# Low words of the expert weights moved from the gate stage to under the first expert tiles

## The chip, the cores and the metric

The kernel runs on 1 core of one Trainium2 chip. The metric is the device time of one execution in microseconds (us); lower is better. TensorE (PE) does the matrix products, PEld is its weight load, VectorE is DVE, ScalarE is ACT, GpSimd is POOL, SyncE is SP. SP issues the plain transfers, POOL the indirect ones.

## What is computed

A layer on 2500 tokens of width 512: a graph step, a linear attention, and a mixture of experts. Only the last concerns the change:

```
x  = x + gnn(layernorm(x)) + mix(layernorm(x))
xf = layernorm(x)
probs  = softmax(xf @ gate_w + router_gamma)          # 8 experts
rw, sel = top_k(probs, 2)
eo[e]  = xf @ expert_w[e] + expert_b[e]
out    = x + sum over the two chosen e of rw * (gam[e] * eo[e] + bet[e])
```

Only the two experts that a token chose are computed for it: the tokens are sorted by expert into tiles of 128 rows.

## The kernel before

Every product in 32-bit floats is made from two words: a high word (ScalarE copies the float into the format that TensorE reads, fp32r) and a low word (VectorE subtracts the high word from the float), and then three products, high by high, high by low, low by high (`three`, L772). So each weight matrix needs, for each of its four blocks of 128 rows, one ScalarE copy and one VectorE subtraction of 128x512. The 8 experts have 32 such blocks; they lie in the tile `We`, with high and low words side by side. A raw block is loaded into the place of its own low word or of a buffer that came free.

The part of the program that the change touches runs like this.

**Gate stage**, 20 token tiles of 128 rows (i = 0 to 19). VectorE adds the two branches (`x_part`, L1376, eight tiles ahead) and takes the statistics; POOL takes the power -0.5 (L573) for four tiles at a time, VectorE makes the bias from it (`nb_part`, L1392), ScalarE normalises into a buffer of eight tiles in `G` (`zf`, L734, three tiles ahead), TensorE transposes (`z_tr`, L959, two tiles ahead), ScalarE takes the high part (L744), VectorE the low part (`t_lo`, L1396), and TensorE multiplies by the gate matrix (`gate_i`, L943). High parts, low parts and transposes have two buffers each, so tile i + 2 waits for tile i. Every four tiles ScalarE copies a row of gate results out (`gate_out`, L725). SP stores the normalised tokens, four tiles at a time (L462).

Between these stand the expert words. `hi_x(n)` (L719) on ScalarE waits for the load of its expert and makes a high word; `lo_x(n)` (L1371) on VectorE waits for that high word and makes the low one. n counts blocks in the order of experts `XO` = 0, 4, 5, 1, 2, 3, 6, 7. From i = 8 on each gate tile has two of each, 24 in all. SP loads experts 0 and 4 at the start of the stage, the next five once the last `x_part` is done (since they land in buffers that hold the branches), and the last, into `G`, when the normalised tokens are stored (L454 to L471).

**Router**: VectorE turns the gate results into probabilities (ScalarE does the exponential, L752, and then the last 8 high words), ranks, counts, positions, the expert of every tile (`ecol`) and the list of tokens (`toks`, L1492). After `toks` VectorE makes the last 8 low words (L1493) and then the weights of the results.

**Expert tiles**, NSL = 47 of them, a fixed number. POOL gathers 128 token rows per tile once `toks` is there (L581), four buffers; TensorE transposes them (`e_tr`, L989, one tile ahead), ScalarE takes the high part (L759), VectorE the low part (`e_lo`, L1518, one tile ahead), TensorE makes the 12 products (`e_mul`, L992) with the weights at an address that it loads from `ecol`, VectorE copies the result out (`e_copy`, L1524), POOL scatters it (L589). Before the first `e_mul`, TensorE waits until all 32 low words are made (L1002). A result bank is used again four tiles later, a copy's buffer three tiles later.

In the before kernel an expert with no token has no tile, so tile i may belong to any expert from 0 up.

Of the kernel before, what the change touches and what calls it, by code (L numbers as in the profile page):

```python
# [9 lines left out]
ALU = mybir.AluOpType  # L10
# [5 lines left out]
NT = 20  # L16
NPAD = NT * P
D = 512
KC = D // P
# [13 lines left out]
NX = 8  # L33
# [9 lines left out]
SELF, WQ, WK, WV, WO, WX = 16, 17, 18, 19, 20, 21  # L43
# [78 lines left out]
def build(nc, x, src, dst, et, w_all, b_all, gam_col, bet_col, insT, gate, rmod, gamw, betw, out,  # L122
          hh_d, ht_d, xn_d, tab_d):
    with ExitStack() as ctx:
# [96 lines left out]
        def raw_x(c, n=1):  # L221
            T, o = (xf[:, :, :, :], 0) if c < 20 else (umf, 20) if c < 28 else (gf4, 28)
            return T[:, c - o:c - o + n, 1, :] if n > 1 else T[:, c - o, 1, :]

        rt = fts[:, 0:15 * NX].rearrange("p (a b) -> p a b", b=NX)
# [90 lines left out]

        S = sem
        XO = (0, 4, 5, 1, 2, 3, 6, 7)
        gate_bank = (0, 1, 2, 3, 7)
        wsrc = w_all.rearrange("m (k p) n -> (m k) p n", p=P)  # L320
        tab_pt = tab_d.rearrange("(p t) c -> p t c", p=P)
# [10 lines left out]
        def wait(eng, name, v):  # L332
            if v > 0:
                eng.wait_ge(S(name), v)
# [19 lines left out]
        def _(sp):  # L354
# [99 lines left out]
            def load_x(e):  # L454
                sp.dma_start(raw_x(KC * e, KC),
                             w_all[WX + e].rearrange("(k p) n -> p k n", p=P)).then_inc(S(f"ld{e}"), 16)

            for e in XO[:2]:
                load_x(e)
            for g in range(NT // 4):  # L460
# [3 lines left out]
                if g == 2:  # L464
                    sp.wait_ge(S("f_x1"), NT)
                    for e in XO[2:7]:
                        load_x(e)
            sp.wait_ge(S("f_tr"), NT)
            sp.wait_ge(S("f_st0"), 16 * 3)
            sp.wait_ge(S("f_st1"), 16 * 2)  # L470
            load_x(XO[7])  # L471

# [121 lines left out]
        def _(act):  # L594
            ch = Chain(act, "act_ch")
# [120 lines left out]
            def hi_x(n):  # L716
                c = KC * XO[n // KC] + n % KC
                act.wait_ge(S(f"ld{c // KC}"), 16)
                act.activation(We[:, c, 0, :], raw_x(c), ACT.Copy).then_inc(S("w_hi"), 1)  # L719

            def gate_out(g):
                act.wait_ge(S("f_gt"), 4 * g + 4)
                if g >= 3:
                    act.wait_ge(S("f_gl"), g - 2)
                act.activation(HS[0:NX, g % 3, :], psb[gate_bank[g]][0:NX, :], ACT.Copy).then_inc(S("f_lt"), 1)  # L725

            def zf(i):
                if i % 4 == 0:
                    act.wait_ge(S("f_nb"), i // 4 + 1)
                if i >= 8:  # L730
                    act.wait_ge(S("f_tr"), i - 7)
                    if i % 4 == 0:
                        act.wait_ge(S(f"f_st{i // 4 % 2}"), 16 * (i // 8))
                act.activation(G[:, i % 8, :], at(i), ACT.Identity, bias=nb[:, i:i + 1], scale=rs[:, i:i + 1]).then_inc(S("f_z"), 1)  # L734
# [3 lines left out]
            for i in range(NT):  # L738
                if i + 3 < NT:
                    zf(i + 3)  # L740
                act.wait_ge(S("f_tr"), i + 1)
                if i >= 2:
                    act.wait_ge(S("f_gt"), i - 1)
                act.activation(sph[:, i % 2, :], psb[4 + i % 2][:], ACT.Copy).then_inc(S("f_hi"), 1)  # L744
                if i % 4 == 1 and i > 4:
                    gate_out(i // 4 - 1)
                if i >= 8:
                    hi_x(2 * (i - 8))
                    hi_x(2 * (i - 8) + 1)
            gate_out(NT // 4 - 1)  # L750
            act.wait_ge(S("f_lg"), 1)
            act.activation(r_ex, r_tmp, ACT.Exp).then_inc(S("f_ex"), 1)  # L752
            for c in range(2 * (NT - 8), NX * KC):
                hi_x(c)

            for i in range(NSL):
                act.wait_ge(S("e_tr"), i + 1)
# [13 lines left out]
        def _(pe):  # L771
            def three(ps, lh, ll, rh, rl, first=True):  # L772
                for k in range(KC):
                    a = pe.matmul(ps, lh(k), rh(k), start=first and k == 0, stop=False)  # L774
                    a = pe.matmul(ps, lh(k), rl(k), start=False, stop=False)  # L775
                    a = pe.matmul(ps, ll(k), rh(k), start=False, stop=k == KC - 1)  # L776
                return a
# [161 lines left out]
            def cut4(T, u):  # L939
                return lambda k: T[:, u % 2, k * P:(k + 1) * P]  # L940
# [44 lines left out]
            def e_tr(i):  # L985
                pe.wait_ge(*token_row(i))
                wait(pe, "e_lo", i - 1)
                for k in range(KC):
                    a = pe.transpose(psb[4 + i % 2][:, k * P:(k + 1) * P], HS[:, i % 4, k * P:(k + 1) * P], ident[:])  # L989
                a.then_inc(S("e_tr"), 1)  # L990

            def e_mul(i):  # L992
                col = pe.value_load(ecol[0:1, i:i + 1], min_val=0, max_val=(NX - 1) * KC * 2 * D)
                pe.wait_ge(S("e_lo"), i + 1)
                wait(pe, "e_cp", i - 3)
                wf = We[:, :, :, :].rearrange("p c h d -> p (c h d)")
                three(psb[i % 4][:], cut4(sph, i), cut4(spl, i),
                      lambda k: wf[:, bass.ds(col + 2 * k * D, D)],
                      lambda k: wf[:, bass.ds(col + (2 * k + 1) * D, D)]).then_inc(S("e_pe"), 1)

            e_tr(0)
            pe.wait_ge(S("w_lo"), KC * (WX + NX))  # L1002
            for i in range(NSL):
                if i + 1 < NSL:
                    e_tr(i + 1)
                e_mul(i)
# [22 lines left out]
        def _(dve):  # L1029
            ch = Chain(dve, "dve_ch")  # L1030
# [335 lines left out]
            dve.wait_ge(S("st_ad"), NP)  # L1366

            def lo_x(n):
                c = KC * XO[n // KC] + n % KC
                dve.wait_ge(S("w_hi"), KC * WX + n + 1)  # L1370
                dve.tensor_tensor(We[:, c, 1, :], raw_x(c), We[:, c, 0, :].bitcast(F32),  # L1371
                                  ALU.subtract).then_inc(S("w_lo"), 1)

            def x_part(i):

                dve.scalar_tensor_tensor(at(i), at(i), 0.0, zmix(i), ALU.max, ALU.add).then_inc(S("f_x1"), 1)  # L1376
                if i % 4:
                    dve.wait_ge(S("f_x1"), i)
                    dve.bn_stats(stn[:, i % 4 - 1, :], at(i - 1))
                if i % 4 == 3:  # L1380
                    dve.wait_ge(S("f_x1"), i + 1)
                    ch(dve.bn_stats(stn[:, 3, :], at(i)))
                    for t in range(i - 3, i + 1):
                        a = dve.bn_aggr(mv[:, t, :], stn[:, t % 4, :])
                    ch(a)
                    q = slice(i - 3, i + 1)
                    dve.tensor_scalar(ve[:, q], mv[:, q, 1], EPS, None, ALU.add).then_inc(S("f_ve"), 1)

            def nb_part(g):
                q = slice(4 * g, 4 * g + 4)  # L1390
                dve.wait_ge(S("f_rs"), g + 1)
                dve.scalar_tensor_tensor(nb[:, q], mv[:, q, 0], -1.0, rs[:, q], ALU.mult, ALU.mult).then_inc(S("f_nb"), 1)  # L1392

            def t_lo(i):
                dve.wait_ge(S("f_hi"), i + 1)
                dve.tensor_tensor(spl[:, i % 2, :], psb[4 + i % 2][:], sph[:, i % 2, :].bitcast(F32),  # L1396
                                  ALU.subtract).then_inc(S("f_lo"), 1)
# [7 lines left out]
            for i in range(NT):  # L1405
                if i % 4 == 0 and 4 <= i <= 12:
                    nb_part(i // 4 + 1)
                if i + 8 < NT:
                    x_part(i + 8)
                t_lo(i)  # L1410
                if i >= 8:
                    lo_x(2 * (i - 8))
                    lo_x(2 * (i - 8) + 1)

            dve.wait_ge(S("f_gl"), NT // 4)
            lg = r_tmp
# [22 lines left out]
            ri = rt[:, 2, :].bitcast(I32)  # L1439
            dve.wait_ge(S("f_pre"), 1)  # L1440
            ch(dve.tensor_scalar(ri, psb[5][:, 32:32 + NX], float(P - 1), None, ALU.add))
            ch(dve.tensor_scalar(ri, ri, 7, None, ALU.arith_shift_right))
            ch(dve.tensor_copy(rt[:, 3, :], ri))
            ch(dve.tensor_tensor_scan(rt[:, 4, :], rt[:, 3, :], rt[:, 3, :], 0.0, ALU.add, ALU.max))
            ch(dve.tensor_tensor(rt[:, 3, :], rt[:, 4, :], rt[:, 3, :], ALU.subtract))
            ch(dve.scalar_tensor_tensor(rt[:, 5, :], rt[:, 3, :], float(P), psb[5][:, 0:NX], ALU.mult, ALU.add))
# [43 lines left out]
            r_tok = r_pos[:, 2 * NT:2 * NT + NSL]  # L1490
            ch(dve.tensor_scalar(r_tok, listed[:, 0, 0], float(NPAD // 2), None, ALU.add))
            dve.tensor_tensor(toks, listed[:, 1, 0], r_tok, ALU.add).then_inc(S("toks"), 1)  # L1492
            for c in range(2 * (NT - 8), NX * KC):  # L1493
                lo_x(c)

            dve.wait_ge(S("e_col"), 1)
            ch(dve.tensor_tensor(by_t(r_ex), by_t(r_ex), rg[:, NX:2 * NX].unsqueeze(1).to_broadcast([P, NT, NX]), ALU.mult))
# [18 lines left out]
            def e_lo(i):  # L1516
                dve.wait_ge(S("e_hi"), i + 1)
                dve.tensor_tensor(spl[:, i % 2, :], psb[4 + i % 2][:], sph[:, i % 2, :].bitcast(F32),  # L1518
                                  ALU.subtract).then_inc(S("e_lo"), 1)

            def e_copy(i):
                dve.wait_ge(S("e_pe"), i + 1)
                wait(dve, f"y_out{i % 3}", 16 * (i // 3))
                dve.tensor_copy(eo[i % 3], psb[i % 4][:]).then_inc(S("e_cp"), 1)  # L1524
# [3 lines left out]
            for i in range(NSL):  # L1528
                if i + 1 < NSL:
                    e_lo(i + 1)  # L1530
                e_copy(i)

            for i in range(2 * NT):
# [47 lines left out]
```

## Time and profile before

| | us |
|---|---|
| median of 3 runs (2201.44 to 2204.99) | 2204.32 |
| the profiled execution, its own time | 2207.67 |
| its span, first to last instruction | 2205.8 |
| TensorE busy (share of the span) | 2009.3 (91%) |
| VectorE busy | 1776.4 (81%) |
| POOL busy | 1357.0 (62%) |
| ScalarE busy | 733.7 (33%) |
| granted TensorE clock, mean | 0.960 |

A granted clock of 1.00 is 2.4 GHz, 0.50 is 1.2 GHz. A row of the timeline has the start in us from the span's start, the duration, the engine, the line, the operation, the tiles written and read, the shapes, and how many instructions it merges. In square brackets stands the idle time of the engine in front of it and what ended it. Rows of one engine can overlap, since an instruction starts before the one ahead of it has drained. So the cost of one in a sequence is the distance of two starts.

### The profile page before, as it was taken

Reading aid. Unit: us, or ns where it says so; the run is one execution under the profiler, and the core shown is the slowest. Engines: PE = TensorE matmul, PEld = TensorE weight load, DVE = VectorE, ACT = ScalarE, POOL = GpSimd, SP = SyncE. Lnnn points to the kernel's source line nnn. Section 1 sums busy time; section 2 is a strip of 40 time slices with the busy share of each in tenths; the row PEclk is TensorE's granted clock in tenths of the full one; section 3 lists DMA queues with packets and bytes.
Section 4 is the critical chain, followed back from the end, with each engine's and each line's share of the span. In section 5 each row is a group of like instructions: output and inputs, shape, how many; then the busy total and the mean of one; then the engine's idle time right before and its main releaser. Section 6 shows DMA issues by size and latency. Waiting matters only on the chain.

```text
span 2205.8 us, 29291 instructions
## 1 busy us (share of the span) xinstructions
PE 2009.3 (91%) x9264; PEld 1556.4 (71%) x9264; DVE 1776.4 (81%) x3579; ACT 733.7 (33%) x1027; POOL 1357.0 (62%) x1205
## 2 busy tenths in 40 slices
PE   5999899999999999999999968988879998648997
PEld 4878777777778888788888746666657777536882
DVE  5698988898888888788888878777889999785447
ACT  3200000000003333333333356566667776451110
POOL 1006777777717777777777778777787776005650
PEclk9999999999999999999999989999999999868995
DMA  5523222222117777787778787776666667344548
GB/s 209 183 106 120 97 100 92 87 73 92 54 43 239 248 241 231 239 245 240 234 250 243 225 233 241 230 215 211 185 207 213 207 214 176 113 155 134 163 146 291
DMA packets 175632, 398.51 MB, mean 181 GB/s; under 512 B 35752, under 2 KB 36136, under 8 KB 175480
## 3 DMA queue, kind: packets, MB, share of 16 engines
q0 software_dynamic: 77776, 220.47, 35.1%
q1 hardware_dynamic: 97704, 176.16, 22.5%
q8 instruction: 77, 1.26, 0.2%
q14 instruction: 75, 0.61, 0.1%
HBM read 283.99 MB, written 112.53 MB: 180 GB/s over the span
## 4 chain that ended last, share of the span: by engine, by line
PE 68%; DVE 17%; DMA 4%; POOL 4%; issue 4%; ACT 2%; DVEq 1%; SPq 0%; ACTq 0%; POOLq 0%
PE ps L774 16%; PE ps L776 16%; PE ps L775 16%; PE ps L804 6%; PE ps L805 5%; PE ps L796 4%; POOL G L567 2%; DVE Gr L1178 2%; POOL xb L567 2%; DVE HS L1169 2%; PE ps L862 1%; DVE G L1101 1%; DVE xTl L1178 1%; DMA G<-h_heads,tbl 1%; PE ps L989 1%
## 5 line engine op out<-in xcount | busy, mean ns | idle before, releaser
L774 PE MATMUL ps<-Wh,xTh 128*128 128x512 f32 x1600 | 643.9, 402 | 16.9 <-DVE Wl L346 10.4
L775 PE MATMUL ps<-Wl,xTh 128*128 128x512 f32 x1600 | 630.0, 394 | 0.0
L776 PE MATMUL ps<-Wh,xTl 128*128 128x512 f32 x1600 | 629.8, 394 | 0.0
L567 POOL DMA_INDIRECT G<-h_heads,tbl x366 | 457.7, 1251 | 212.9 <-issue 119.1
L542 POOL DMA_INDIRECT table_scratch<-msg x333 | 331.4, 995 | 220.9 <-DVE msg L1108 119.6
L612 ACT ACTIVATE spp<-G 128x1024 fp32r<-128x1024 f32 x232 | 245.4, 1059 | 430.8 <-PE ps L805 223.4
L774 PEld LDWEIGHTS ps<-Wh,xTh 128*128 128x128 f32 x1600 | 303.7, 190 | 86.6 <-DVE Wl L346 11.2
L776 PEld LDWEIGHTS ps<-Wh,xTl 128*128 128x128 f32 x1600 | 303.2, 189 | 65.7
L775 PEld LDWEIGHTS ps<-Wl,xTh 128*128 128x128 f32 x1600 | 303.6, 190 | 62.8
L1169 DVE TENSOR_TENSOR HS<-ps,brd 128x512 f32<-128x512 f32 x320 | 220.6, 689 | 157.2 <-PE ps L776 146.8
L1184 DVE TENSOR_TENSOR acc<-ps,acc 128x512 f32 x372 | 255.0, 686 | 69.9 <-PE ps L805 60.6
L567 POOL DMA_INDIRECT G<-h_tails,tbl x210 | 256.1, 1219 | 68.6 <-issue 57.6
L1178 DVE TENSOR_TENSOR Gr<-G,spp 128x1024 fp32r<-128x1024 f32 x232 | 283.1, 1220 | 13.7 <-ACT spp L612 13.3
L804 PE MATMUL ps<-spp,ohr 128*128 128x512 f32 x548 | 226.0, 412 | 38.6 <-DVE Gr L1178 26.3
L342 ACT ACTIVATE Wh<-Wraw 128x512 fp32r<-128x512 f32 x80 | 49.8, 624 | 564.1 <-DMA Wraw<-in_w_all 444.7
L567 POOL DMA_INDIRECT xb<-h_tails,tbl x162 | 194.1, 1198 | 52.3 <-issue 45.0
L805 PE MATMUL ps<-Gr,ohr 128*128 128x512 f32 x464 | 183.7, 396 | 0.0
L804 PEld LDWEIGHTS ps<-spp,ohr 128*128 128x128 f32 x548 | 103.8, 190 | 76.9 <-DVE Gr L1178 37.0
L796 PE MATMUL ps<-G 128*128 128x372 f16 x666 | 121.1, 322 | 0.1
L1175 DVE TENSOR_TENSOR ohr<-iotaf,tbl 128x256 fp32r<-128x256 f32 x274 | 116.2, 424 | 0.0
L1122 DVE TENSOR_SCALAR G<-G 128x128 f16<-128x128 f16 x333 | 112.6, 338 | 0.0
L804 PE MATMUL ps<-xTh,xTl 128*128 128x512 f32 x196 | 83.8, 428 | 28.3 <-DVE Gr L1178 18.7
(291 smaller groups left out, 2927.4 us busy)
## 6 DMA issues: line engine op xcount, KB each, us to landing
h_heads<-HS SPq DMA_DIRECT2D x160, 256.0 KB, 2.0
h_tails<-HS SPq DMA_DIRECT2D x160, 256.0 KB, 3.7
Wraw<-in_w_all SPq DMA_DIRECT2D x84, 256.0 KB, 4.0
xb<-xn_scratch SPq DMA_DIRECT2D x60, 256.0 KB, 4.3
G<-h_heads SPq DMA_DIRECT2D x40, 256.0 KB, 4.5
xb<-in_betw SPq DMA_DIRECT2D x32, 256.0 KB, 4.5
G<-h_heads,tbl POOLq DMA_INDIRECT x366, 4.6
table_scratch<-msg POOLq DMA_INDIRECT x333
```

What stands on the lines that cost most here:

```text
L542: pool.indirect_dma_start(out=tab_d, out_offset=bass.IndirectOffsetOnAxis(ap=adr[:, c:c + 1], axis=0), in_=pay[:, c, :], in_offset=None).t ...
L567: pool.indirect_dma_start(out=raw(st)[:, j, :], out_offset=None, in_=hh_d if st < SH else ht_d, in_offset=bass.IndirectOffsetOnAxis(ap=tbl ...
L612: act.activation(high(st), raw(st), ACT.Copy).then_inc(S("st_hi"), 1)
L774: a = pe.matmul(ps, lh(k), rh(k), start=first and k == 0, stop=False)
L775: a = pe.matmul(ps, lh(k), rl(k), start=False, stop=False)
L776: a = pe.matmul(ps, ll(k), rh(k), start=False, stop=k == KC - 1)
L796: a = pe.matmul(psb[5 + j][:, 0:TH], so_p[:, c % SO, j, :], so_t[:, c % SO, :], start=c == 0, stop=c == EC - 1)
L804: pe.matmul(ps, hot(st)[:, j, :], high(st)[:, j, :], start=j == 0, stop=False)
L805: a = pe.matmul(ps, hot(st)[:, j, :], low(st)[:, j, :], start=False, stop=j == 1)
L1169: dve.tensor_tensor(to, psb[i % HB][:], brd[:, q % 2, :], ALU.add).then_inc(S("h_ev"), 1)
L1178: dve.tensor_tensor(low(st), raw(st), high(st).bitcast(F32), ALU.subtract).then_inc(S("st_lo"), 1)
L1184: dve.tensor_tensor(acc[:, bass.ds(col, D)], pair_bank(st)[:], acc[:, bass.ds(col, D)], ALU.add).then_inc(S("st_ad"), 1)
```

## The change

Four edits. The router counts at least one tile for every expert, so tile i belongs to an expert no higher than i. The low words go in an order of their own, `LO` = 0, 4, 1, 2, 3, 5, 6, 7. Gate tiles have one high and one low word each from i = 12 on, 8 in all; ScalarE makes the other 24 high words after the exponential, VectorE makes 8 low words after `toks` (those of experts 1 and 2) and the last 16 (of 3, 5, 6, 7) three to a round of the tile loop, between `e_lo(i + 1)` and `e_copy(i)`. TensorE's one wait for all low words is replaced by a wait in each of the first 8 tiles, for the experts up to the tile's number.

```diff
+        LO = (0, 4, 1, 2, 3, 5, 6, 7)
+        LATE = 4 * KC
...
-                if i >= 8:
-                    hi_x(2 * (i - 8))
-                    hi_x(2 * (i - 8) + 1)
+                if i >= NT - 2 * KC:
+                    hi_x(i - NT + 2 * KC)
             gate_out(NT // 4 - 1)
             act.wait_ge(S("f_lg"), 1)
             act.activation(r_ex, r_tmp, ACT.Exp).then_inc(S("f_ex"), 1)
-            for c in range(2 * (NT - 8), NX * KC):
-                hi_x(c)
+            for n in range(2 * KC, NX * KC):
+                hi_x(n)
...
                 pe.wait_ge(S("e_lo"), i + 1)
+                if i < NX:
+                    pe.wait_ge(S("w_lo"), KC * (WX + 1 + max(LO.index(e) for e in range(i + 1))))
...
-            pe.wait_ge(S("w_lo"), KC * (WX + NX))
...
             def lo_x(n):
-                c = KC * XO[n // KC] + n % KC
-                dve.wait_ge(S("w_hi"), KC * WX + n + 1)
+                e, k = LO[n // KC], n % KC
+                c = KC * e + k
+                dve.wait_ge(S("w_hi"), KC * (WX + XO.index(e)) + k + 1)
...
-                if i >= 8:
-                    lo_x(2 * (i - 8))
-                    lo_x(2 * (i - 8) + 1)
+                if i >= NT - 2 * KC:
+                    lo_x(i - NT + 2 * KC)
...
-            ch(dve.tensor_copy(rt[:, 3, :], ri))
+            ch(dve.tensor_scalar(rt[:, 3, :], ri, 1, None, ALU.max))
...
-            for c in range(2 * (NT - 8), NX * KC):
-                lo_x(c)
+            for n in range(2 * KC, LATE):
+                lo_x(n)
...
             for i in range(NSL):
                 if i + 1 < NSL:
                     e_lo(i + 1)
+                for n in range(LATE + 3 * i, min(LATE + 3 * i + 3, NX * KC)):
+                    lo_x(n)
                 e_copy(i)
```

## Rows read from the trace of the kernel before

**Rows 1.** Windows: busy us (count) by engine; then PEclk, DMA share, GB/s.

```profile
1918.00:1937.00 19.00, 11.16 (x135) 9.74 (x134) 17.81 (x40) 16.05 (x28) 2.01 (x2) 1.00 0.30 112
1937.00:1962.00 25.00, 16.72 (x167) 14.61 (x165) 20.33 (x40) 17.65 (x33) 1.01 (x1) 0.80 0.80 295
1962.00:1991.00 29.00, 5.96 (x44) 3.82 (x44) 25.79 (x91) 4.60 (x9) 0.00 (x0) 0.50 0.12 36
2004.00:2147.00 143.00, 143.00 (x716) 118.23 (x715) 62.16 (x90) 26.91 (x45) 84.18 (x86) 1.00 0.49 157
```

**Rows 2.** Timeline of VectorE in the gate stage.

```profile
1923.16 0.68 DVE L1396 TENSOR_TENSOR spl<-ps,sph 128x512 fp32r<-128x512 f32 x1
...
1929.16 0.16 DVE L1392 SCALAR_TENSOR_TENSOR nb<-mv,rs 128x4 f32<-128x4 f32 x1 [0.53 <-POOL rs L573]
...
1929.84 0.68 DVE L1396 TENSOR_TENSOR spl<-ps,sph 128x512 fp32r<-128x512 f32 x1
1930.44 1.28 DVE L1371 TENSOR_TENSOR We<-xf,We 128x512 fp32r<-128x512 f32 x2
...
1941.92 0.69 DVE L1396 TENSOR_TENSOR spl<-ps,sph 128x512 fp32r<-128x512 f32 x1
...
1946.13 0.69 DVE L1396 TENSOR_TENSOR spl<-ps,sph 128x512 fp32r<-128x512 f32 x1 [0.41 <-ACT sph L744]
...
1958.89 0.69 DVE L1396 TENSOR_TENSOR spl<-ps,sph 128x512 fp32r<-128x512 f32 x1
...
1961.64 0.32 DVE L1417 TENSOR_TENSOR brd<-ps,rg 128x160 f32<-128x160 f32 x1 [0.86 <-PE ps L951]
```

**Rows 3.** Timeline of ScalarE in the gate stage.

```profile
1925.42 0.60 ACT L744 ACTIVATE sph<-ps 128x512 fp32r<-128x512 f32 x1 [0.49 <-PE ps L776]
...
1943.76 1.15 ACT L719 ACTIVATE We<-UM 128x512 fp32r<-128x512 f32 x2 [5.06 <-DMA UM<-in_w_all]
1944.82 0.80 ACT L734 ACTIVATE G<-acc,nb,rs 128x512 f32<-128x512 f32 x1
1945.52 0.57 ACT L744 ACTIVATE sph<-ps 128x512 fp32r<-128x512 f32 x1
1946.00 0.57 ACT L725 ACTIVATE HS<-ps 8x512 f32<-8x512 f32 x1
1946.47 1.13 ACT L719 ACTIVATE We<-UM 128x512 fp32r<-128x512 f32 x2
```

**Rows 4.** Timeline of SP's queue: load of expert 5.

```profile
1938.35 0.37 SPq L455 DMA_DIRECT2D UM<-in_w_all  x1
```

**Rows 5.** Timeline of TensorE: transposes of the gate stage, a product of expert tile 3.

```profile
1915.52 1.06 PE L959 MATMUL ps<-ident,G 128*128 128x128 f32 x4
...
1917.65 0.71 PE L959 MATMUL ps<-ident,G 128*128 128x128 f32 x4
...
1940.87 1.09 PE L959 MATMUL ps<-ident,G 128*128 128x128 f32 x4 [2.87 <-DVE spl L1396]
...
2010.47 0.48 PE L774 MATMUL ps<-We,sph 128*128 x1
```

**Rows 6.** Timeline of VectorE from the token list into the tiles.

```profile
1991.32 2.49 DVE L1371 TENSOR_TENSOR We<-UM,We 128x512 fp32r<-128x512 f32 x4
...
1997.96 0.69 DVE L1518 TENSOR_TENSOR spl<-ps,sph 128x512 fp32r<-128x512 f32 x1
...
2007.10 0.69 DVE L1524 COPY Wraw<-ps 128x512 f32<-128x512 f32 x1 [1.46 <-PE ps L776]
2008.17 0.69 DVE L1518 TENSOR_TENSOR spl<-ps,sph 128x512 fp32r<-128x512 f32 x1 [0.38 <-ACT sph L759]
```

**Rows 7.** Timeline of ScalarE: high part of expert tile 0.

```profile
1997.08 0.60 ACT L759 ACTIVATE sph<-ps 128x512 fp32r<-128x512 f32 x1 [28.32 <-PE ps L989]
```

**Rows 8.** Timeline of POOL: a gather beside low words, one in the tile stage.

```profile
1993.80 1.43 POOL L581 DMA_INDIRECT HS<-xn_scratch,fts  x1 [0.30 <-issue]
...
2014.18 0.97 POOL L581 DMA_INDIRECT HS<-xn_scratch,fts  x1 [0.92 <-PE ps L989]
```

## The prediction

> **What bounds the kernel now.** I read the windows first, to see which engine is full in which stretch [rows 1]. The columns after the stretch are its length, the busy time of PE, PEld, DVE, ACT and POOL with counts, the granted clock, the DMA share and GB/s. The change touches only the last quarter of the program: the gate stage (from about 1912 to 1962 us), the router (1962 to 1991) and the 47 expert tiles (1999 to 2148). In the gate stage TensorE is busy for 16.72 of 25 us while VectorE has 20.33; in the router VectorE has 25.79 of 29; in the tile stage TensorE is busy for all 143.00 of 143 us and VectorE for only 62.16 [rows 1]. So the low words of the expert weights stand in two stretches where VectorE sets the pace and could stand in one where it is idle for more than half.
>
> Next, VectorE in order of time [rows 2]. The low part of gate tile 8 (t_lo, L1396) starts at 1929.84; the first pair of expert low words follows at 1930.44, and the low part of tile 12 starts only at 1941.92. That of the last tile, 19, starts at 1958.89, and the router's first operation at 1961.64. The reader is to see that no idle time stands before the rows up to 1941.92: here VectorE's own work is the pace.
>
> Then ScalarE [rows 3]: after the high part of tile 12 it wants the first high word of expert 5 and waits 5.06 us for its load ("<-DMA UM"). Then it goes without a gap: tile 13's z, high part, gate row, two expert high words, next z. Its pace, not VectorE's, holds the second half of the gate stage; VectorE waits there for sph (0.41 us before the row at 1946.13) [rows 2].
>
> TensorE in the gate stage [rows 5] has idle time in front of each tile, so it is the bound only when its clock is down.
>
> **The change, part by part.** The high and low words of experts go from two per gate tile from tile 8 on to one per gate tile from tile 12 on.
>
> (a) *Tiles 8 to 11.* Eight low words leave VectorE there. Two take 1.28 us as one row, but the spacing of their starts is about 0.60 each (each row overlaps the next), so 8 x 0.60 = 4.8 us. Given back: nb_part of the last group will have no low words in front of it, so it waits for POOL's power as the group before it did, 0.53 us [rows 2]. Net 4.27: tile 12's low part starts at 1941.92 - 4.27 = 1937.65. ScalarE also loses eight high words there, but it isn't the pace, so these count zero. Their cover is the 0.49 us and more that it waits each tile for TensorE or VectorE [rows 3].
>
> (b) *Tiles 12 to 19.* Before, 1958.89 - 1941.92 = 16.97 us. The load wait of 5.06 us goes completely: the eight words still made here are of experts 0 and 4, loaded at the start of the stage, and expert 5's are asked for only after the exponential, about 1952, by when a load now issued near 1935 (that of before was issued at 1938.35, after the last x_part, and ended the wait at 1943.76 [rows 3, 4]) has landed. ScalarE's pace then comes from the spacing of its starts [rows 3]: z 0.70 (1944.82 to 1945.52), high part 0.48, gate row 0.47, two expert words 1.06 (1943.76 to 1944.82), so one 0.53. The z of tile 16 starts at about 1937.77 (0.1 us or so behind nb). Tile 13 takes 0.70 + 0.48 + 0.47 + 0.53 = 2.18, each of tiles 14 to 16 takes 1.71 (2.24 with two words). From tile 17 on there is no z and the pace is the loop of two buffers: a low part's start to the high part two tiles on is 1925.42 - 1923.16 = 2.26 us, high part to low part 0.61 (1945.52 to 1946.13) [rows 2, 3]. High parts: tile 14 at 1937.77 + 2.18 + 0.70 = 1940.65, tile 15 at 1942.36, tile 16 at 1944.07, tile 17 at 1942.36 + 0.61 + 2.26 = 1945.23, tile 18 at 1946.94, tile 19 at 1945.23 + 2.87 = 1948.10; low part of tile 19 at 1948.71. That is 10.2 us earlier than 1958.89, of which 5.9 are from this part. VectorE carries 1.2 us per tile here, so it isn't the pace. The rest of the stage, 1958.89 to 1961.64, is unchanged.
>
> I take off 0.4 us for a spell at half clock. At the full level nothing here waits for TensorE's rate; at half, z transposes and gate products of a tile take 2.13 us together (1915.52 to 1917.65, with no idle time) [rows 5] against ScalarE's 1.71, so each such tile loses 0.42; I take one tile. Ends: 0 and the whole of rival 1.
>
> (c) *Router.* ScalarE makes 24 high words there instead of 8: 24 x 0.53 = 12.7 us beside VectorE's 29, no term. The last expert's load lands earlier as well. max instead of a cast (L1443) costs the same row. Zero; the cover is ScalarE's 4.60 busy of 29 [rows 1].
>
> (d) *At the token gather.* Both kernels make eight low words after toks (24 to 31 before, those of experts 1 and 2 after), 4 to a row of 2.49 us [rows 6]. The first e_lo starts at 1997.96, 0.28 us after ScalarE's 1997.08 + 0.60 [rows 6, 7]: gather and low words end together, and stay so. Zero. The one wait for all of w_lo on TensorE was met when VectorE came to that e_lo, since the low words stand ahead of it, so removing it is worth zero.
>
> (e) *Under the tiles.* Sixteen low words, three per tile. A tile takes 143/45 = 3.18 us (45 high parts in the window) [rows 1]. VectorE's copy starts at 2007.10, the next e_lo at 2008.17 [rows 6]; with three words behind it, VectorE comes to the next copy at 2008.17 + 4 x 0.60 = 2010.6 instead of about 2010.3. That delays the copy by 0.3 us, but e_lo behind it starts only at 2008.17 + 3.2 = 2011.4 since it waits for sph, so the lag doesn't add up. TensorE needs e_lo's words of tile 3 (end 2008.86) at 2010.47 [rows 5, 6], 1.6 us later. Tile 3's expert is ready when word 19 is made, in round 1 of VectorE's loop; every later word is ready at least one round ahead. Zero on TensorE. The seven waits more on TensorE I bound by 0 and by POOL's 0.30 us of issue [rows 8] each, 2.1 us; TensorE's array never idles there, its queue runs ahead, so I take 0.
>
> **A rule against it.** POOL's gather call beside low words took 1.43 us; in the tile stage it takes 0.97 and POOL then idles 0.92 [rows 8]. Two calls per tile slowed by 0.46 each use up just that 0.92, so the row says no cost. The Trainium skill ("SBUF — State Buffer", Who interferes with whom) says that a VectorE instruction with two SBUF inputs, as a low word is, contends with a GpSimd instruction that reads SBUF, for its whole length.
>
> **Sum.** -10.2 + 0.4 = -9.8 us; with 0.1 for the many small waits, -9.7. Profiled execution: span 2205.8 to 2196.1, its time 2207.67 to 2198.0. It stood 3.35 us above the median of the runs, 2204.32, so the forecast is 2194.6.
>
> **Rivals.**
> 1. *Half clock through the second half of the gate stage.* For: before, the clock was 0.80 in 1937 to 1962, and at 1940.87, after 2.87 us idle, four transposes took 1.09 us [rows 1, 5]. Against: that idle time came from the low words and the load; at the 1.8 us pace of 1918 to 1937 the clock was 1.00. Price: from tile 13's low part (about 1939.1) six tiles at 2.13 = 1951.9 instead of 1948.7: gain 10.2 - 3.2 - 0.1 = 6.9, 2197.4. Chance 0.17. The Trainium skill ("TensorE: Matmul & The Clock Gate", Wait — 56ns, not 53.3ns?) has 106.7 ns start to start for a cold matmul of 128 columns; an estimate from it, 16 x 106.7 = 1.71 us, would make this rival cost nothing, but the row has 2.13.
> 2. *Only part (a) comes.* Something else late (a store that frees z's buffer, the loads at 0.80 DMA share [rows 1]) takes the place of the load wait. Gain 4.3, 2200.0, within 0.2%. Chance 0.06. Against: the stores are issued as soon as z is made, and that is no later than before.
> 3. *Gather starved.* POOL blocked for all three words of a tile, 1.8 us against 0.92 idle: 0.9 x 6 tiles = 5.3 us late, of which the gather's lead takes 3.9 (three tiles, 9.5 us, less the 5.6 from the token list at about 1991.5 to the first high part at 1997.08 [rows 7]). Costs 1.4: 2196.0. Chance 0.05.
> 4. *Slower: VectorE late under the tiles.* If a low word cost over 0.60 + 1.6/3 = 1.1 us beside the matmuls, e_lo would miss its 1.6 us of slack, TensorE would idle each tile and its clock fall to half: 6 tiles x 3.2 = 19 us, against 9.7 won: 2213.9. For: the tile stage has only a fifth of this load per tile on VectorE now. Against: VectorE wrote beside a full TensorE all through the program. Chance 0.04.
> 5. *It doesn't do what it says:* if the words still held the gate stage, no change, 2204.3. The diff shows that they leave it. Chance 0.01.
>
> **The numbers.** Forecast 0.67, rivals as above. A measurement of this kernel can tell about 0.2%, 4.4 us, from no change, so faster is below 2199.9: 0.67 + 0.17 + 0.05 and rounding, 0.89; same 0.07 (rivals 2, 5); slower 0.04. The range reaches down to 2191.5 (no half-clock spell, and some 2.5 us that runs differ) and up to 2199.7 (rival 1 and the 2.1 of the waits), leaving out rivals 2, 4 and 5 and the tails.
>
> **What would show it.** Right: no wait <-DMA UM on ScalarE before the exponential; t_lo of tile 12 about 7.8 us after that of tile 8, of tile 19 some 19 us after; router to first e_lo unchanged (36.3 us); 47 tiles unchanged in length with VectorE near full in the first six. Wrong: clock near 0.5 after tile 12, idle time on TensorE before a tile's first product <-DVE We or <-DVE spl, or a gather that lands late.

## The result, and the profile after

The changed kernel takes 2195.36 us (median of 10 runs, 2189.78 to 2198.45) against 2203.76 us for the kernel before (10 runs, 2201.44 to 2208.02). The ratio is 0.996, 95% interval 0.995 to 0.9969, so 8.4 us less, between 6.8 and 11.0. Forecast was 2194.6, 9.7 below the 2204.32 known then.

The profiled execution has a span of 2192.0 us, 13.8 below that of before. Not all of this is the change. VectorE's low part of gate tile 8 starts 3.49 us earlier (1926.35 against 1929.84), and up to there both kernels issue the same work. In ten of the twelve traces of other kernels than the one before, those with the same work up to this point (all but b1 and c3 below), it lies anywhere from 1924.63 to 1929.12. From it on, stages can be compared. Below are the starts of VectorE's low parts, the same points as in [rows 2]; lines in the changed kernel are numbered one to three higher (t_lo is L1399, the low words L1374, the high words L721).

Timeline of VectorE in the gate stage, changed kernel:

```profile
1926.35 0.68 DVE L1399 TENSOR_TENSOR spl<-ps,sph 128x512 fp32r<-128x512 f32 x1
...
1934.15 0.17 DVE L1395 SCALAR_TENSOR_TENSOR nb<-mv,rs 128x4 f32<-128x4 f32 x1 [0.53 <-POOL rs L575]
1934.23 0.68 DVE L1399 TENSOR_TENSOR spl<-ps,sph 128x512 fp32r<-128x512 f32 x1
1934.83 0.68 DVE L1374 TENSOR_TENSOR We<-xf,We 128x512 fp32r<-128x512 f32 x1
...
1945.53 0.69 DVE L1399 TENSOR_TENSOR spl<-ps,sph 128x512 fp32r<-128x512 f32 x1
...
1948.29 0.33 DVE L1419 TENSOR_TENSOR brd<-ps,rg 128x160 f32<-128x160 f32 x1 [1.46 <-PE ps L952]
```

Tile 8 to tile 12 takes 7.88 us instead of 12.08, tile 12 to tile 19 takes 11.30 instead of 16.97. The 0.53 us that the last nb now waits for POOL is there as forecast.

Timeline of ScalarE, from the high part of tile 12 on, and the words after the exponential (answers to [rows 3]):

```profile
1932.20 0.60 ACT L746 ACTIVATE sph<-ps 128x512 fp32r<-128x512 f32 x1 [0.49 <-PE ps L777]
1932.69 0.62 ACT L721 ACTIVATE We<-xf 128x512 fp32r<-128x512 f32 x1
1934.35 0.82 ACT L736 ACTIVATE G<-acc,nb,rs 128x512 f32<-128x512 f32 x1 [1.03 <-DVE nb L1395]
1935.21 0.60 ACT L746 ACTIVATE sph<-ps 128x512 fp32r<-128x512 f32 x1
...
1936.70 0.80 ACT L736 ACTIVATE G<-acc,nb,rs 128x512 f32<-128x512 f32 x1
...
1938.40 0.80 ACT L736 ACTIVATE G<-acc,nb,rs 128x512 f32<-128x512 f32 x1
...
1949.36 0.34 ACT L753 ACTIVATE brd<-brd 128x160 f32<-128x160 f32 x1 [1.57 <-DVE brd L1421]
1949.60 2.17 ACT L721 ACTIVATE We<-UM 128x512 fp32r<-128x512 f32 x4
...
1959.99 2.17 ACT L721 ACTIVATE We<-G 128x512 fp32r<-128x512 f32 x4
```

No row of ScalarE waits for a load any more. It repeats its z after 1.70 us (the forecast had 1.71). The 24 high words run without a gap beside the router and are over at 1959.99 + 2.17 = 1962.16, long before the token list at 1977.98.

The windows of the changed kernel, columns as in [rows 1]:

```profile
1937.00:1952.00 15.00, 9.12 (x115) 7.84 (x113) 11.33 (x27) 11.95 (x23) 0.00 (x0) 0.99 1.04 387
1952.00:1981.00 29.00, 5.96 (x44) 3.81 (x44) 26.30 (x87) 10.16 (x20) 1.84 (x2) 0.50 0.13 41
1995.00:2138.00 143.00, 142.22 (x711) 117.22 (x710) 66.87 (x99) 25.72 (x43) 83.52 (x86) 1.00 0.48 157
```

The clock in the second half of the gate stage was 0.99 where it had been 0.80. This is not where the gain comes from: in the kernel before, ScalarE has no idle time of note between 1943.76 and the high part of tile 19, so TensorE's rate held nothing there; c1 and c2 below ask the same from the other side. The last window reaches 1 us past the last result copy (2136.99), and TensorE's 0.78 us of idle time lie there. Next, VectorE from the token list into the tiles (answers to [rows 6]):

```profile
1977.98 4.94 DVE L1374 TENSOR_TENSOR We<-xf,We 128x512 fp32r<-128x512 f32 x8
...
1984.62 0.69 DVE L1520 TENSOR_TENSOR spl<-ps,sph 128x512 fp32r<-128x512 f32 x1
...
1993.76 0.69 DVE L1526 COPY Wraw<-ps 128x512 f32<-128x512 f32 x1
1994.54 0.69 DVE L1520 TENSOR_TENSOR spl<-ps,sph 128x512 fp32r<-128x512 f32 x1
1995.15 1.89 DVE L1374 TENSOR_TENSOR We<-UM,We 128x512 fp32r<-128x512 f32 x3
1996.95 0.69 DVE L1526 COPY tbl<-ps 128x512 f32<-128x512 f32 x1
```

A round with three words, copy to copy, takes 3.19 us and has almost no idle time left, where in [rows 6] a copy waited 1.46 us for TensorE. Yet the rounds are no longer than before: once, at the second tile, a copy comes after 3.48 us instead of 3.21, and when the words are over one comes after 2.91, so the delay of 0.3 us that the forecast had is there and is given back. Router start to first low part is 36.33 us (36.32 before), and from there to the last result copy 152.37 us (152.66 before). Counted from the first result copy it is 146.71 us (146.73 before).

### The profile page after: what moved, and what is told of

It reads as the page before. It is cut to its first block, busy times and chain, and to the rows that moved or that the text cites. A ratio compares the mean times of both kernels' runs of the same rounds, so it can differ in the third digit from the quotient of the medians.

```text
span 2192.0 us, 29294 instructions
## 1 busy us (share of the span) xinstructions
PE 2003.8 (91%) x9264; PEld 1552.6 (71%) x9264; DVE 1776.8 (81%) x3579; ACT 735.1 (34%) x1027; POOL 1356.8 (62%) x1205
## 4 chain that ended last, share of the span: by engine, by line
PE 70%; DVE 18%; issue 3%; POOL 3%; DMA 3%; ACT 1%; DVEq 1%; SPq 0%; ACTq 0%; POOLq 0%
PE ps L775 16%; PE ps L777 16%; PE ps L776 16%; PE ps L805 6%; PE ps L806 6%; PE ps L797 4%; DVE Gr L1180 2%; POOL G L569 2%; DVE HS L1171 2%; DVE xTl L1180 1%; PE ps L863 1%; DVE G L1103 1%; DVE acc L1186 1%; POOL xb L569 1%; PE ps L990 1%
## 5 line engine op out<-in xcount | busy, mean ns | idle before, releaser
L775 PE MATMUL ps<-Wh,xTh 128*128 128x512 f32 x1600 | 642.8, 402 | 16.9 <-DVE Wl L348 10.3
```

## The experiments

The kernels ran in three groups (a, b, c), each beside the kernel before; "below" is meant against that one. This table has each stage by the starts of VectorE's rows: gate tile 8 to 12, 12 to 19, tile 19 to the first expert tile's low part, and that to the last result copy.

| kernel | 8 to 12 | 12 to 19 | to first tile | tiles | median us | ratio to before, 95% |
|---|---|---|---|---|---|---|
| before | 12.08 | 16.97 | 39.07 | 152.66 | 2203.76 | |
| the change | 7.88 | 11.30 | 39.09 | 152.37 | 2195.36 | 0.996 (0.995 to 0.9969) |
| a0_after | 7.88 | 11.30 | 39.09 | 152.97 | 2194.4 | 0.9955 (0.9937 to 0.9973) |
| a1_low_only | 8.14 | 16.94 | 39.07 | 152.69 | 2199.0 | 0.9983 (0.9972 to 0.9994) |
| a2_early_pairs | 12.08 | 11.58 | 39.10 | 151.97 | 2196.25 | 0.9972 (0.996 to 0.9983) |
| a3_at_gather | 8.23 | 11.30 | 48.87 | 151.90 | 2202.15 | 0.9996 (0.9986 to 1.0006) |
| b1_high_early | 7.88 | 10.33 | 39.10 | 152.95 | 2192.24 | 0.9954 (0.994 to 0.9967) |
| b2_load3 | 7.89 | 11.30 | 39.09 | 152.39 | 2194.96 | 0.996 (0.9948 to 0.9972) |
| b3_load4 | 8.23 | 11.31 | 39.09 | 162.20 | 2204.72 | 1.0013 (1.0003 to 1.0024) |
| c1_load_wait | 7.88 | 13.96 | 39.07 | 152.14 | 2198.03 | 0.9979 (0.9967 to 0.999) |
| c2_two_late | 7.88 | 14.28 | 39.05 | 151.40 | 2197.82 | 0.9977 (0.9967 to 0.9986) |
| c3_high_early | 7.98 | 10.33 | 39.08 | 152.61 | 2192.98 | 0.9956 (0.9942 to 0.997) |
| c4_after | 8.22 | 11.31 | 39.08 | 151.87 | 2194.27 | 0.996 (0.9944 to 0.9975) |

The kernel before took 2203.05, 2203.15 and 2202.74 us in the three groups. The second and third column repeat to 0.05 us between kernels with the same work in them. The first has two values, and they go with the clock: 7.88 in the traces with a granted clock of 0.95 to 1.00 in this stretch, 8.22 and 8.23 in those with 0.79 (a3, b3, c4), though c3 has only 7.98 at 0.79. The column of the tiles varies by 1.6 us, and nearly all of that lies in the first tile, whose result copy comes 4.99 to 6.27 us after its low part. There TensorE comes out of the router at half clock: the copy comes after 6.27 us where the clock of the fifth and sixth us was 0.52 (a0), 5.98 at 0.66 (a1), 5.66 at 0.83 (the change) and 4.99 to 5.27 at 1.00. From the first copy to the last it is 146.69 to 146.73 us in every kernel but c2 (146.41) and b3 (157.00), so the tiles are better compared there.

### The change again

> The changed kernel as it is, to have its time beside the other runs of this group. It was measured at 8.4 us below the kernel before (median of 10). Every theory expects some 8 to 10 us below again; from the low part of gate tile 8 to that of tile 19 the trace has 19.2 us (29.05 in the kernel before).

> The change as it is, for the comparison within the group: 8 to 10 us below the kernel before, tile 12 to tile 19 in 11.3 us.

8.7 and 8.5 us below. The stages are those of the first trace, but for one: in c4, tiles 8 to 12 take 8.22 us instead of 7.88, at a granted clock of 0.79. The window of this stretch in c4:

```profile
1928.19:1936.41 8.22, 6.36 (x62) 5.79 (x59) 7.38 (x18) 5.75 (x10) 1.01 (x1) 0.79 0.25 73
```

### Only the low words move

```diff
-                if i >= NT - 2 * KC:
-                    hi_x(i - NT + 2 * KC)
+                if i >= 8:
+                    hi_x(2 * (i - 8))
+                    hi_x(2 * (i - 8) + 1)
...
-            for n in range(2 * KC, NX * KC):
+            for n in range(2 * (NT - 8), NX * KC):
                 hi_x(n)
```

> Only VectorE's low words move; ScalarE makes its high words where it did, two per gate tile from tile 8 on. Theory (the second half of the gate stage is held by ScalarE's words and the load of expert 5, the first half by VectorE's words): ScalarE's pace of 2.24 us per tile takes over at once, the load is asked for some 3.5 us earlier and is waited for as before; gain 3.5 to 4.5 us over the kernel before, and a wait of about 5 us <-DMA UM stays. Rival (VectorE's low words were the whole cost of the stage): all of the 9.9 us of the change.

4.0 us below: only part (a) of the gain. Tiles 8 to 12 are quick (8.14), tiles 12 to 19 take what they took before (16.94), though VectorE has half the words there. One figure of the expectation was wrong, the length of the load wait. Timeline of ScalarE in this kernel:

```profile
1935.39 0.57 ACT L746 ACTIVATE sph<-ps 128x512 fp32r<-128x512 f32 x1
1938.15 1.15 ACT L721 ACTIVATE We<-UM 128x512 fp32r<-128x512 f32 x2 [2.19 <-DMA UM<-in_w_all]
```

It is 2.19 us, not 5, because the load, counted from tile 8's low part, is issued 3.5 us earlier (1932.86 after 1927.85, against 1938.35 after 1929.84) and ScalarE comes to it only 0.7 us earlier. Still the second half is no shorter. Counted from tile 12's low part, where that half begins, the wait ends 2.16 us later here (1935.99 to 1938.15) and 1.84 us later in the kernel before (1941.92 to 1943.76). So the length of a wait in a trace isn't its price, and the two kernels of the third group were made to find that price.

### Eight words at tiles 8 to 11

```diff
-                if i >= NT - 2 * KC:
-                    hi_x(i - NT + 2 * KC)
+                if 8 <= i < 8 + KC:
+                    hi_x(2 * (i - 8))
+                    hi_x(2 * (i - 8) + 1)
```

and the same for `lo_x`.

> The first eight words stay where the kernel before had them, two per tile at gate tiles 8 to 11, and tiles 12 to 19 have none; the other 24 as in the change. Theory: tiles 8 to 12 take 12.1 us as in the kernel before (part a of the gain lost, 4.3), the load wait is gone, and tiles 12 to 19 run at the loop of two buffers, 1.43 us a tile, 10.0 us instead of 16.97; gain 7.0 over the kernel before, 2.9 less than the change. Rival (only the load wait mattered, where the words stand is free): gain 5.1. If VectorE's words at tiles 8 to 11 are free, the gain is that of the change or more.

6.8 us below by the runs (3.7 to 8.8), 5.4 by the two gate stages. The stages say more. Tiles 8 to 12 take 12.08, as in the kernel before: the words are not free where VectorE is the pace, and part (a) is lost in full. Tiles 12 to 19 took 11.58 instead of the 10.0 expected. One window of this kernel and two rows of TensorE's timeline show why:

```profile
1936.00:1950.00 14.00, 12.97 (x147) 11.65 (x145) 6.23 (x11) 7.97 (x14) 0.01 (x1) 0.86 1.04 390
```

```profile
1938.48 1.11 PE L961 MATMUL ps<-ident,G 128*128 128x128 f32 x4
...
1943.30 0.63 PE L961 MATMUL ps<-ident,G 128*128 128x128 f32 x4
```

TensorE is busy for 12.97 of 14 us at a granted clock of 0.86, so here it ran in part at the lower level: four transposes take 1.11 us at first and 0.63 later. b1 below has VectorE's words in this stretch and full clock, and takes 10.33. The 1.25 us between them lie in the first two tiles, 2.05 and 2.52 us in a2 against 1.61 and 1.65 in b1; the five behind take 7.01 and 7.07 us. So rival 1 of the prediction is real in this kernel, over two tiles, and absent from tiles 12 to 19 of the changed one in all its traces (clock 1.00).

### All remaining low words at the gather

```diff
-        LATE = 4 * KC
+        LATE = NX * KC
```

> As the change, but all 24 remaining low words are made after the token list, ahead of the first tile, and none under the tiles. Theory (the eight words there are hidden by the gather of 5 us, any more is not, and under the tiles they are free): 16 x 0.60 = 9.6 us more than the change, so about the time of the kernel before, within 0.5 us. Rival (the gate stage alone gives the gain, and it does not matter where the words go): the time of the change.

The stage from tile 19 to the first expert tile grows from 39.09 to 48.87, by 9.78 us (9.6 expected). The runs are level with the kernel before (0.9996). VectorE makes 24 words in a row:

```profile
1977.14 7.44 DVE L1374 TENSOR_TENSOR We<-xf,We 128x512 fp32r<-128x512 f32 x12
1984.51 4.94 DVE L1374 TENSOR_TENSOR We<-UM,We 128x512 fp32r<-128x512 f32 x8
1989.37 2.49 DVE L1374 TENSOR_TENSOR We<-G,We 128x512 fp32r<-128x512 f32 x4
```

while ScalarE had the first high part ready at 1983.02 + 0.60. So the gather hides no more than eight words: each of the sixteen others costs its 0.61 us. Nearly all of the gain is there only because they have a free place under the tiles.

### Three or four subtractions more in each tile round

```diff
                 for n in range(LATE + 3 * i, min(LATE + 3 * i + 3, NX * KC)):
                     lo_x(n)
+                if 8 <= i < NSL - 1:
+                    for n in range(3 * (i - 8), 3 * (i - 7)):
+                        wait(dve, "spare", n - 1)
+                        w = D - 48 * (n % 2)
+                        dve.tensor_tensor(spare[n % 2], We[:, 0, 1, 0:w].bitcast(F32), We[:, 0, 0, 0:w].bitcast(F32),
+                                          ALU.subtract).then_inc(S("spare"), 1)
                 e_copy(i)
```

and with 4 in place of 3. `spare` are two free stretches of `tbl`; the subtractions are of 512 and 464 columns in turn, so a little less than a low word on average.

> As the change, with three subtractions more of a low word's size (512 and 464 columns in turn, both inputs in SBUF, result not used) on VectorE in each of the tile rounds 8 to 45, 38 rounds. It measures what three words in a round cost, 38 times over. Theory (a round holds e_lo, three words and a copy, 5 x 0.60 + 0.2 = 3.2 us, in the 3.2 us of a tile, and TensorE waits for none of it): 0 to 1 us above the change. Rival (each word delays TensorE, through the low part or through POOL's gather and scatter): 0.3 us or more a round, 11 us or more.

> The same with four subtractions more in each of the rounds 8 to 45. Theory: a round of VectorE takes 3.2 + 0.6 = 3.8 us against TensorE's 3.2, so after the slack of 1.6 us is used up, three rounds on, TensorE waits about 0.5 us a round <-DVE: 35 x 0.5 = 18 us above the change, with the clock staying at 1.00. If idle time of 0.5 us a tile brought the clock to half, it would be 60 us or more. If the slack is larger than the rows say, less than 5 us.

With three, 38 rounds cost nothing: tiles 152.39 us, 8.2 us below, as the change, and 146.71 us from the first copy to the last, again as the change. This is the claim of part (e) over 38 rounds instead of six. TensorE is busy for all of the window, VectorE for 103.87 of 110:

```profile
2020.00:2130.00 110.00, 110.00 (x550) 90.86 (x550) 103.87 (x173) 20.33 (x34) 74.42 (x68) 1.00 0.50 161
```

With four, the tiles take 162.20 us, 9.8 more than in the change (157.00 from the first copy, 10.3 more), and the whole gain is gone: the kernel stands 0.1% above the one before (1.0003 to 1.0024). Windows and VectorE's timeline of this kernel:

```profile
2020.00:2140.00 120.00, 118.28 (x554) 92.89 (x554) 120.00 (x207) 20.52 (x35) 94.22 (x66) 1.00 0.46 147
```

```profile
2051.75 0.68 DVE L1526 COPY Wraw<-ps 128x512 f32<-128x512 f32 x1
2052.36 0.67 DVE L1520 TENSOR_TENSOR spl<-ps,sph 128x512 fp32r<-128x512 f32 x1
2052.95 2.38 DVE L1540 TENSOR_TENSOR tbl<-We 128x512 f32<-128x512 f32 x4
2055.26 0.68 DVE L1526 COPY Wraw<-ps 128x512 f32<-128x512 f32 x1
```

VectorE has no idle time at all and sets a round of 3.51 us; the expected 3.8 had kept 0.2 us of waits that vanish once VectorE is the pace, and the operations follow each other after 0.58 to 0.61. So the excess is 0.31 us a round, not 0.5; 38 x 0.31 less the 1.6 us of slack that the prediction had is 10.2 us. On TensorE it stands ahead of a tile's first product, which comes 0.67 us after the transposes instead of 0.35 in b2. The place holds three words and no fourth. The clock stayed at 1.00, so an excess of this size costs itself and no more; rival 4 had priced it with a fall to half clock.

POOL lost its idle time too. Its timeline in b3:

```profile
2052.98 1.51 POOL L591 DMA_INDIRECT h_heads<-Wraw,fts  x1 [0.30 <-issue]
2054.80 1.38 POOL L583 DMA_INDIRECT HS<-xn_scratch,fts  x1 [0.30 <-issue]
2056.48 1.51 POOL L591 DMA_INDIRECT h_heads<-Wraw,fts  x1 [0.30 <-issue]
```

A round of POOL is 3.50 us here as well. VectorE shows no idle time, so it is the pace; whether POOL alone would have held the round at the same length stays open.

### ScalarE's high words early

```diff
-                if i >= NT - 2 * KC:
-                    hi_x(i - NT + 2 * KC)
+                for n in {0: range(0, 4), 3: range(4, 6), 7: range(6, 8)}.get(i, ()):
+                    hi_x(n)
```

> As the change, but ScalarE makes its eight high words of the gate stage where it waits: four after the high part of tile 0, two after tile 3, two after tile 7. VectorE's eight low words stay one per tile from tile 12. Theory (from tile 12 to 16 ScalarE's sum of 1.71 us is the pace): the pace falls to the loop of two buffers, 1.43 us, and tile 12 to tile 19 takes 10.0 to 10.4 us instead of 11.3, so 1.0 us below the change and 0 to 0.5 lost if a high word early in the stage delays a z. Rival (TensorE or the loop was the pace anyway): the same as the change, 11.3 us.

> The kernel with ScalarE's eight high words made early, once more beside the change in the same group. In its trace tile 12 to tile 19 took 10.33 us against 11.30. Theory: 1.0 us below the change (some 0.05%), less than these runs resolve; the trace again 10.3 to 10.5.

Tiles 12 to 19 take 10.33 us in both traces, 0.97 less than the change. The runs are 10.9 and 9.8 us below, beside 8.5 for the change in the same group as the second; the intervals overlap, so only the stage shows that it is better, and by 1.0 us. It is the best version found. With the words gone, ScalarE waits for TensorE again (timeline of b1):

```profile
1938.50 0.60 ACT L746 ACTIVATE sph<-ps 128x512 fp32r<-128x512 f32 x1 [0.35 <-PE ps L777]
1939.76 0.60 ACT L746 ACTIVATE sph<-ps 128x512 fp32r<-128x512 f32 x1 [0.66 <-PE ps L777]
```

That is the loop of two buffers. Taking VectorE's words out of it too would not shorten it: a2 has none there, and its last five tiles, at full clock, take 7.01 us against 7.07.

### The load wait alone

```diff
+                if i == NT - 2 * KC:
+                    act.wait_ge(S("ld5"), 16)
                 if i >= NT - 2 * KC:
                     hi_x(i - NT + 2 * KC)
```

> As the change, but ScalarE waits at gate tile 12 for the load of expert 5, as the kernel before did, and makes no word of it there. It prices the load wait alone. The load is issued after the last x_part (1931.24 in the trace of the change) and landed 5.3 to 5.4 us later in the two traces with the wait, so ScalarE stands until about 1936.6 where it now goes on with tile 16's z at 1934.35. Theory (the wait is the larger part of the second half's gain, the number of words the smaller): tile 12 to tile 19 takes 11.3 + 2.3 to 3.0 = 13.6 to 14.3 us, 2.3 to 3.0 us above the change. Rival (the wait's full 5.06 us comes back): 16.3 us. Rival (it is covered by the wait for nb and the loop): under 1 us.

Tiles 12 to 19 take 13.96 us, 2.66 more than the change; 4.7 us below by the runs. The wait is 3.84 us long:

```profile
1936.40 0.63 ACT L721 ACTIVATE We<-xf 128x512 fp32r<-128x512 f32 x1 [3.84 <-DMA UM<-in_w_all]
...
1939.12 0.80 ACT L736 ACTIVATE G<-acc,nb,rs 128x512 f32<-128x512 f32 x1
...
1940.82 0.80 ACT L736 ACTIVATE G<-acc,nb,rs 128x512 f32<-128x512 f32 x1
```

Of it, 1.2 us cost nothing, and 1.03 of them are the time that ScalarE in the change waits for nb in any case (row at 1934.35 above). The clock is not in this price, though it fell too, to 0.57 in the first half of this stretch:

```profile
1933.99:1940.97 6.98, 6.52 (x51) 5.61 (x50) 3.30 (x6) 4.57 (x9) 0.00 (x0) 0.57 1.05 393
```

Behind the wait ScalarE repeats its z after 1.70 us, as in the change at full clock, and waits for nothing.

### Two words per tile from tile 12, no load wait

```diff
-        LO = (0, 4, 1, 2, 3, 5, 6, 7)
-        LATE = 4 * KC
+        LO = (0, 4, 5, 1, 2, 3, 6, 7)
+        LATE = 6 * KC
...
                 if i >= NT - 2 * KC:
-                    hi_x(i - NT + 2 * KC)
+                    hi_x(2 * (i - NT + 2 * KC))
+                    hi_x(2 * (i - NT + 2 * KC) + 1)
```

and the same for `lo_x`; the loops behind begin at 4 * KC.

> Sixteen words in the gate stage instead of eight, two per tile from tile 12 on, experts 5 and 1 among them, which have landed by tile 16; eight low words after the token list, eight under the tiles. No load wait. Theory: ScalarE's pace of 2.24 us for tiles 13 to 16 as in the kernel before, whose tiles 12 to 19 without the wait are 16.97 - 5.06 = 11.9 us; so 11.9 to 12.5 us instead of 11.3, 0.6 to 1.2 us above the change. Rival (ScalarE's and VectorE's words themselves were the cost there): 14 us or more, since eight pairs more at 0.53 + 0.60 us come back.

Here the theory failed and the rival held. Tiles 12 to 19 take 14.28 us, 2.98 more than the change, though nothing waits for a load and the clock is full:

```profile
1934.00:1950.00 16.00, 10.72 (x132) 9.42 (x132) 14.19 (x29) 15.29 (x29) 1.01 (x1) 1.00 1.01 364
```

ScalarE is busy for 15.29 of 16 us and has no idle time up to tile 19; VectorE waits for it up to tile 16 and has no idle time either from there to tile 19. So the 2.98 us are the price of the second pair of words, high and low; c2 doesn't part the two engines. (a1 does for the low words alone: with one low word and two high ones per tile the stage is as long as before.)

It was wrong to take 16.97 - 5.06 for the cost without the wait. The high part of tile 12 on ScalarE in the kernel before:

```profile
1938.11 0.60 ACT L744 ACTIVATE sph<-ps 128x512 fp32r<-128x512 f32 x1 [0.38 <-PE ps L776]
```

In the kernel before, VectorE's low part of tile 12 started 3.81 us after ScalarE's high part (1938.11 to 1941.92), since VectorE was behind with its words; in the change it is 2.03 (1932.20 to 1934.23). So the stretch that I measured from 1941.92 began with ScalarE's wait already running, since 1938.70: only 1.84 of the 5.06 us lie in it.

## Why the prediction was right, and where it wasn't

**What bounds.** Right: VectorE up to tile 12, ScalarE from there, VectorE's router, TensorE in the tiles. a1 moved the low words alone and got the first half only; b1 took the high words out of tiles 12 to 19 as well and shortened the second half only.

**(a)** Forecast 4.27, trace 4.20 (12.08 - 7.88). The step held with its 0.53 us given back.

**(b)** Forecast 5.9, trace 5.67 (16.97 - 11.30). The start of tile 19's low part came 19.18 us after tile 8's, where the forecast has 18.87. The sum was walked instruction by instruction and is right to 0.3. Its commentary was not: "the load wait of 5.06 us goes completely" reads as if 5.06 of it were the wait and the rest words. Of the 5.06 us only 1.84 lie behind the low part of tile 12. c1 and c2 put the two back one at a time: the wait costs 2.66 us, the second pair of words per tile 2.98. Their sum is 5.64 us. a1, which has the wait and the second high word but not the second low word, also stands 5.64 us above the change in this stage, so the two prices fit the whole of 5.67; c2 alone doesn't say how much of the 2.98 is the high word's. Rival 2, the gain of part (a) only, came in no trace of the change; it is what a1 gets, with the high words left in place.

**The 0.4 us for half clock** was not needed in the first trace or in a0, where the clock was 0.99 to 1.00 in both halves. With it off, the walk gives 10.2 against a measured 9.87 in the two gate columns, so it is luck that the two errors, 0.3 and 0.4 us, cancel in the sum. A spell of this size does occur, but earlier than the forecast put it: c4 has one in tiles 8 to 12, for 0.34 us. Rival 1, a whole second half at half clock, came in no trace of the change.

An estimate from the Trainium skill ("TensorE: Matmul & The Clock Gate", Wait — 56ns, not 53.3ns?), the prediction's 16 x 106.7 ns = 1.71 us, would have had half clock cost nothing beside ScalarE's 1.71 us. a2's two tiles at the lower level took 2.05 and 2.52 us, so they go with the row of 2.13 us and against that estimate.

**(c), (d)** Zero and zero: 36.33 against 36.32. The reading behind (d), that gather and low words end together, was slightly off: no idle time stands before the first low part (1984.62), so VectorE's own row of work, eight words and five small router steps, ends it, 0.28 us after the high part is ready in the kernel before. a3 shows what that means: every word more is paid in full.

**(e)** Zero on TensorE: 146.71 us from the first copy to the last against 146.73, and b2 holds it over 38 rounds. The seven waits more, which the range had at up to 2.1 us, cost nothing that these stages show. The bound for rival 4 was wrong: it asked for a word of 1.1 us to eat 1.6 us of slack. That slack is spent once; what counts round after round is VectorE's own 3.19 of 3.2 us, and a fourth word goes over it at its normal 0.6 (b3). Its price of 19 us was wrong too for an excess of this size, as the clock did not fall.

**The rule against it.** POOL's gather was not slowed in the tile stage, 0.97 us as before; the scatter behind it was, from 0.99 to 1.29. First the scatter in the kernel before, next to the gather of [rows 8], then POOL's rows in the changed kernel, beside the words and behind them:

```profile
2015.45 0.99 POOL L589 DMA_INDIRECT h_heads<-Wraw,fts  x1 [0.30 <-issue]
```

```profile
1994.14 0.97 POOL L583 DMA_INDIRECT HS<-xn_scratch,fts  x1 [0.63 <-PE ps L990]
1995.41 1.29 POOL L591 DMA_INDIRECT h_heads<-Wraw,fts  x1 [0.30 <-issue]
...
2008.21 0.99 POOL L591 DMA_INDIRECT h_heads<-tbl,fts  x1 [0.30 <-issue]
```

POOL's idle time falls from 0.92 to 0.63 us and stays above zero, so nothing follows. By the rule of the Trainium skill ("SBUF — State Buffer", Who interferes with whom) a call that reads SBUF while a low word runs would contend with it; these rows agree in direction: the call that coincides with the three words is longer by 0.3 us, less than one word, and the other isn't.

**Size.** Stages give 9.9 us in the gate; the runs give 8.4 (6.8 to 11.0), 8.7 and 8.5. The difference is no larger than what three other parts vary by from trace to trace: the start at tile 8 (1924.63 to 1929.84), the first expert tile (4.99 to 6.27 us), and the time from the last result copy to the end (54.2 to 55.3). In other kernels runs and stages differ both ways: a2 is 6.8 us below by the runs and 5.4 by the gate stages, b1 10.9 and 10.8, c1 4.7 and 7.2. So no part of the kernel is shown to give the missing 1.0 to 1.5 us back. Since only one trace of the kernel before exists here, it stays open whether its late start at tile 8 is typical.

## What to carry to other kernels

Work that can run at several places is worth moving when the engine that does it sets the pace where it stands and idles where it could go; add up that engine's round at the new place first, since it fits as many pieces as the round has room (here three of 0.60 us in 3.2), and what goes over is paid in every round (0.31 us with a fourth). Relaxing an order (one tile for every expert, so that tile i needs few weights) cost nothing here and is what opens the place. Don't price a wait by its length in the trace: of the 5.06 us here only 1.84 lay in the stretch that they were taken from, and a wait of 3.84 us put into the changed kernel cost 2.66, because another engine was late by then too; take a wait out, or put it back, to know.

## What the runs showed that I had not expected

TensorE kept a granted clock of 1.00 for 120 us in b3 while each of its rounds was held up by 0.31 us. A scatter call of POOL that falls together with subtractions of two SBUF operands grows from 0.99 to 1.29 us and is back at 0.99 when they are over, and with VectorE full all the time both calls grow (to 1.51 and 1.38). The first expert tile takes 4.99 to 6.27 us by when the clock rises behind the router, and the 46 tiles after it repeat to 0.04 us together in all kernels with the same work but one. And the first 1920 us of the program, with the same instructions, end anywhere within some 5 us (1924.63 to 1929.84 at gate tile 8), which is why an effect of 1 us is seen in a stage and not in the medians.
